# Two-layer attention kernel: the next image's chunks a convolution sooner, the spread behind the k v product, output stores released by channel half

## The edit

Three edits, nothing else:

- RAW_SLOTS goes from convolutions 2 to 9 to convolutions 0 to 7, and STAT_SLOT from 3 to 2, so chunk e is measured in slot 2e + 5 in place of 2e + 7, and the moments are taken in slot 21 in place of 23. The wait for the 24 projection units moves with the first raw load to behind convolution 0's loads.
- In slots 8, 12 and 15 the `spread` steps go from the head of the list to behind the others, `kv` among them, on PE and DVE. `high` and `low` still come last.
- Each output store waits for the update of its own channel half only.

```
-RAW_SLOTS = (2, 3, 4, 5, 6, 7, 8, 9)
-STAT_SLOT = 3
+RAW_SLOTS = (0, 1, 2, 3, 4, 5, 6, 7)
+STAT_SLOT = 2
...
-            steps = [("spread", c, 0) for c in SPREADS.get(s, ())] + steps
+            steps = steps + [("spread", c, 0) for c in SPREADS.get(s, ())]
             return steps + [("high", c, 0) for c in HIGHS.get(s, ())] + [("low", c, 0) for c in LOWS.get(s, ())]
...
                     for t in range(0, RB, 2):
-                        sp.wait_ge(s_fin, (img * PAIRS + 1) * 2 * NC + 2 * (h * RB + t + 2) + 3)
                         for k in range(KT):
+                            sp.wait_ge(s_fin, (img * PAIRS + 1) * 2 * NC + 2 * (h * RB + t + 2) + 2 + k)
                             sp.dma_start(row_pairs(out_v[img, :, k, :], h, t), row_pairs(X[:, k, :], h, t)).then_inc(s_out[h], 16)
```

## The computation

```
x = x + L0(gn(x))   # rmsnorm, q k v projection, softmax(q) over d, softmax(k) over pixels,
                    # context = k v^T, out = context q, W_out, rmsnorm
x = x + L1(gn(x))   # qkv = W x (768 rows); agg = grouped 8x8 mix of a 5x5 depthwise convolution of qkv
                    # per head of 8: q, k relu; kv = k^T [v 1]; out = q kv / (q sum k)
                    # proj, batch norm
```

## Where the time went without the edit

| | us |
|---|---|
| median of three runs | 892.47 |
| the three runs | 886.21, 892.47, 904.82 |
| the profiled execution's own time | 879.95 |
| its span, cores 0 and 5 (the longest) | 878.1 |
| its span, core 3 (the shortest) | 871.1 |

### Profiler output for the unedited kernel

The page is one execution under the profiler, slowest core; times in us unless marked ns, Lnnn a source line. Parts: engine busy times, 40 slices in busy tenths (PEclk is TensorE's granted clock), DMA queues, the critical chain, the costliest instruction groups (busy, mean ns, idle before and its releaser), DMA issues.

```text
span 878.1 us, 27175 instructions; the slowest of 8 cores (871.1 to 878.1 us)
## 1 busy us (share of the span) xinstructions
PE 739.7 (84%) x11842; PEld 435.9 (50%) x11842; DVE 623.0 (71%) x1037; ACT 472.0 (54%) x738; POOL 232.5 (26%) x315
## 2 busy tenths in 40 slices
PE   0588693899899999997898979579999989999986
PEld 0256442455454646454465754244655464655544
DVE  5899758766776657687667993875778755667854
ACT  0687584654665255435448846566566525534551
POOL 0669967600000300000039713780000020000001
PEclk9999897999999999999899998879999999999998
DMA  8231350024554002756338100002355310244536
GB/s 247 73 133 40 98 166 1 1 70 92 133 132 123 16 10 62 198 149 201 87 105 254 76 2 0 1 0 70 70 126 142 110 49 1 71 107 119 146 97 191
DMA packets 58325, 82.79 MB, mean 94 GB/s; under 512 B 6880, under 2 KB 35424, under 8 KB 57184
## 3 DMA queue, kind: packets, MB, share of 16 engines
q1 hardware_dynamic: 58208, 81.06, 34.4%
HBM read 31.13 MB, written 13.11 MB: 50 GB/s over the span
## 4 chain that ended last, share of the span: by engine, by line
PE 62%; DVE 18%; issue 6%; ACT 6%; DMA 3%; POOL 2%; SPq 1%; POOLq 0%; DVEq 0%; ACTq 0%
PE PS L1714 15%; PE PS L1609 12%; PE PS L1556 4%; PE PS L1733 4%; PE PS L1802 4%; PE PS L1538 4%; PE PS L1635 3%; PE PS L1698 3%; PE PS L1811 3%; PE PS L1472 2%; DVE CT L1172 2%; PE PS L1566 2%; DVE ST L1060 2%; DMA XN<-in_x 1%; DMA QA<-OV 1%
## 5 line engine op out<-in xcount | busy, mean ns | idle before, releaser
L1714 PE MATMUL PS<-CT,CW 64*32 64x512 f16 x5760 | 178.5, 381 | 10.4 <-issue 6.7
L1172 DVE COPY CT<-CT 32x2176 f16<-32x2176 f16 x192 | 137.9, 718 | 27.5 <-DMA CT<-QKV 21.9
L739 POOL TENSOR_TENSOR QAH_SPLIT<-QA,QAH_SPLIT 128x512 fp32r<-128x512 f32 x16 | 21.0, 1311 | 446.7 <-ACT QAH_SPLIT L966 446.7
L1714 PEld LDWEIGHTS PS<-CT,CW 64*32 64x32 f16 x5760 | 78.7, 92 | 90.3 <-issue 30.1
L1609 PE MATMUL PS<-XN,W 128*128 128x512 f16 x528 | 115.3, 379 | 5.3 <-DVE QKV L1184 3.5
L1184 DVE SCALAR_TENSOR_TENSOR QKV<-PS,QKV 128x512 f16<-128x512 f32 x96 | 65.6, 690 | 51.3 <-ACT QKV L901 30.1
L901 ACT ACTIVATE QKV<-PS 128x512 f16<-128x512 f32 x96 | 56.9, 598 | 55.3 <-PE PS L1609 48.2
L1609 PEld LDWEIGHTS PS<-XN,W 128*128 128x128 f16 x528 | 51.0, 98 | 68.8 <-DVE QKV L1184 5.1
L1281 DVE SCALAR_TENSOR_TENSOR X<-PS,VEC,X 128x512 f32<-128x512 f32 x64 | 45.8, 746 | 28.4 <-PE PS L1733 28.4
L1538 PE MATMUL PS<-DIRECT_SPLIT,PD 128*128 128x512 f32 x192 | 53.9, 418 | 3.4 <-DVE X L1281 3.2
L1733 PE MATMUL PS<-QAH_SPLIT,PA 128*128 128x512 f32 x192 | 49.9, 401 | 8.2 <-DVE QAH_SPLIT L1143 5.9
(11 more groups left out here) (190 smaller groups left out, 1420.0 us busy)
## 6 DMA issues: line engine op xcount, KB each, us to landing
CT<-QKV SPq DMA_DIRECT2D x192, 144.5 KB, 2.7
X<-in_x SPq DMA_DIRECT2D x4, 2048.0 KB, 12.1
out_y<-X SPq DMA_DIRECT2D x16, 512.0 KB, 4.5
CW<-wc_split SPq DMA_DIRECT2D x48, 160.0 KB, 3.6
XN<-in_x SPq DMA_DIRECT2D x14, 512.0 KB, 6.1
QA<-OQ SPq DMA_DIRECT2D x32, 128.0 KB, 2.5
WPA<-in_wpa SPq DMA_DIRECT2D x16, 128.0 KB, 2.4
QA<-OK SPq DMA_DIRECT2D x16, 128.0 KB, 2.5
```

Source lines behind the costliest of these rows:

```text
L1172: V.tensor_copy(CT[to:to + 32, m, :, h, 0:NB * WP], CT[low:low + 32, m, :, h, WP:(NB + 1) * WP]).then_inc(s_cth, 1)
L1714: last = MM_(PS[32 * g:32 * g + 32, 2 * m + R, :].rearrange("p (b w) -> p b w", w=W), CW[64 * R:64 * R + 64, n % CWR, g % 2, a, dx, :], mv ...
```

## Timing with the edit

New time over old: 0.983, so faster.

The changed kernel takes 875.5 us (median of 10 executions, 867.5 to 906.0) against 892.7 us (10 executions, 879.8 to 915.3) for the kernel before, run beside it: a ratio of 0.983, with a 95% interval of 0.976 to 0.990. The ratio leaves out slow executions, in which one die's cores had a lower granted clock than the other's; the medians keep them. That is 15 us by the ratio. The lowest executions differ by 12.3 us. The profiled executions differ by 11.4 us in the longest span (878.1 and 866.7) and by 10.6 in the mean of the eight cores' spans (875.0 and 864.4). Forecast were 5.2. So the direction holds, and the sum is short by half or more.

The account below looks back on a forecast made before the run. PE was taken as the bound, idle 14 us in the first image's second pair. Gains of 2.4 (loads and stats), 2.1 (spread) and 0.7 (stores) sum to 5.2 us, off 889.3: 884, range 873 to 896.

Parts of the forecast that it names:

- Loads and stats: End of the first image's second pair: earlier moments remove PE's 2.43 us idle before the group average; gain 2.4, other costs 0.
- as core 0 is as slow as core 5, the slower of the two sets the sum at 2.4: Second pair's end: core 5 might gain 5.1 us without its half-clock stretch, but core 0 limits the gain to 2.4.
- fast rival: Second pair's end: the half-clock stretch goes too, 5.1 us in place of 2.4, sum 7.9, time 881; chance 0.12.
- Nothing takes the wait's place: Second pair's end: once the 2.43 us idle goes, variance and line 1256 hold PE only 0 to 0.3 us.
- Spread: Slots 8, 12, 15 of four pairs: `kv` fills PE's wait in slot 8, 0.52 us per pair, 2.1 in all.
- kv still waits for the same copy: Slot 8, first pair of an image: that copy ends half a us ahead of line 1123, so gain 0.5 too.
- so PE gains nothing: Slots 12 and 15: spread and `kv` both wait for the same copy, so reordering them gains 0 and costs 0.
- Stores: Last output stores: the k = 0 store waits for one update less, so the end comes 0.7 us sooner.
- Nothing: Slot 8's gain lost at the next CT landing, line 1256 replaces the moments; only stores' 0.7 stays, 888.6; chance 0.14.
- Slower: Slots 8, 12, 15: DVE's products end 1.12 us later and PE waits for copies; 10.3 us slower, 899.6; chance 0.08.

Follow-up runs that it names:

- average-later kernel: Kernel before with `gavg` moved behind the first direct product and first `den` of the last quad, moments as late as before; ratio 0.994 (0.989 to 1.000).
- three single ratios: Kernel before with one part of the change each: loads and stats 0.995, spread behind the k v product 0.995, split stores 0.998.
- filler: 128 semaphore increments ahead of PE's first wait, in the kernel before and the changed one; no ratio; changed kernel with it 906.6 us against 872.1.
- burst: Changed kernel with raw loads 1 to 5 sent together behind CT 1, statistics and moments earlier; median 889.7 us against 883.7 before, too few for a ratio.
- repeated changed kernel: The changed kernel run once more, unaltered, beside the kernel with raw loads 2 to 5 waiting for direct turns; median 889.5 us in six executions.
- paced kernel: Changed kernel with early loads and stats, raw loads 2 to 5 waiting for direct turns 3, 5, 7, 8; 874.4 us, ratio 0.986 to kernel before.

## Afterwards

### Why the prediction was right, and where its sum was not

- **Direction and range: right.** 875.5 lies in 873 to 896, at its lower end. The ratio is within 2% of before, but its interval reaches to 2.4%. The forecast of 884 was a ratio of 0.994 to the 889.3 it started from; the measured interval, 0.976 to 0.990, does not hold it. The sum was too small, by half or more; that the time fell in the range is owed to its width, which was made for the spread of the runs, and so in part to luck.
- **Loads and stats: mechanism right, the term mis-sized.** The wait of 2.43 went, the convolutions' copies and slot 5 paid nothing, CT 8's wait stayed, all as forecast; the term was 2.4 and measured 3.4 (2.5 on core 0, 5.3 on core 5). The failing step is "as core 0 is as slow as core 5, the slower of the two sets the sum at 2.4". Four of eight cores had the half-clock stretch, and one core without it does not make it free. The fast rival was right that the stretch goes with its idle time: after, all eight cores stay at 2.4 GHz in this tail. The Trainium skill (TensorE: Matmul & The Clock Gate, "HAM oscillation — how this bites in real kernels") says that idle stretches bring the clock down; the trace agrees on the 33 tails at 1.2 GHz and not on the 15 that idled as long and kept 2.4 GHz. How the cores' tails add up in the kernel's time can't be told from one execution.
- **Nothing takes the wait's place: right for the change.** The average-later kernel shows that line 1256 would (1.31 us) if the moments had stayed.
- **Spread: direction right, size 2.1 against 3.9 alone and 5.3 in the whole change, over the four stages.** Of the 5.3, 3.3 are waits, 1.1, 0.8, 1.0 and 0.5 by stage, and most of the rest is "issue" time, which hangs on where the blocks of instructions end. Three sub-steps failed. "kv still waits for the same copy", so 0.5 in the first pair too: the first half of `kv` doesn't wait, and the idle time in slot 8 fell by 1.14 - 0.33 = 0.8. Of slots 12 and 15, "so PE gains nothing": slot 15 gains 0.63 - 0.24 = 0.4 in the first pair, for the same reason. And idle time put down to "issue" was not read at all: 8.5 us of it stood in line 1714's group on core 0 before (first row), and 4.3 after (second row):

```profile
L1714 PE MATMUL PS<-CT,CW 64*32 64x512 f16 x5760 | 178.7, 381 | 13.1 <-issue 8.5 <-DVE CT L1172 4.6
```

```profile
L1714 PE MATMUL PS<-CT,CW 64*32 64x512 f16 x5760 | 176.4, 380 | 8.0 <-issue 4.3 <-DVE CT L1172 3.6
```

- **Stores: right.** 0.7 forecast, 0.66 measured.
- **The rivals.** "Nothing" fell: both of its halves were absent. "Slower" fell: DVE's later products were in nobody's way, and no stage grew. The "fast" rival had its mechanism right and was still too small, as it took over the spread's 2.1.
- **Not accounted for:** some 4 us between the ratio (15 us) and the profiled means (10.6). The interval reaches down to 9 us, so it holds the smaller number, and the three single ratios give 11 us. No cause was looked for.

### What to carry to other kernels

Before a wait is costed, look at which semaphore value each half of the next step needs: a step that can start on half of its input, put ahead of one that needs all, gains more than the wait's own row shows. Read idle time put down to "issue" as a resource of its own (the fetch of a long unrolled stream): number the engine's instructions and see whether its "issue" gaps stand at one place modulo the block, and compare orders with and without a filler of instructions before you believe the last us of a gain. Here the order kept its 3.3 us of waits under the filler and lost nearly all of its 2.3 us of "issue" time. And loads brought forward need a pace: the same loads won 3.9 us of the stage as a burst and 6.4 when each waited for its turn.

### What the hardware did that I had not expected

- **Instruction fetch stalls a busy PE.** Gaps of 1.06 to 2.54 us in a run of matmuls whose data were all there, at the border of some blocks of 16 KB of PE's stream (all 869 over 0.4 us at places 187 to 189 of 256), and one of 5.58 under a burst of loads. They fall on other work when 128 instructions are put ahead of them.
- **A granted clock between the two levels.** In some executions a pair of cores ran for long stretches between about 53 and 212 us at 0.81 of the full clock. Windows of the repeated changed kernel, core 2, then core 0:

```profile
60.00:100.00 40.00, 37.47 (x570) 29.67 (x562) 37.21 (x60) 30.52 (x51) 35.55 (x46) 0.81 0.26 66
```

```profile
60.00:100.00 40.00, 32.24 (x521) 24.35 (x519) 38.81 (x64) 30.05 (x50) 39.39 (x49) 1.00 0.23 55
```

The first projection takes 32.7 us on such a core and 28.3 on the others, and the span is some 14 us longer (878.6 and 864.2). In that execution it was cores 2 to 5, in the paced kernel's all but 2 and 3, each time in pairs.
